# Reordering the start of a fused transformer block: landing order, roots of the first norm, and the split of K's weights

**Profiler page.** One profiled execution on the slowest core, in us unless ns is written; L12 is line 12 of the kernel. 1 busy time (PEld: TensorE's weight loads), 2 busy tenths in 40 slices (PEclk: granted clock), 3 DMA queues, 4 the chain that ended last, 5 costly groups with the idle time before them and its releaser, 6 DMA issues.

```text
span 66.2 us, 1504 instructions; the slowest of 8 cores (65.0 to 66.2 us)
## 1 busy us (share of the span) xinstructions
PE 60.0 (91%) x553; PEld 45.5 (69%) x553; DVE 46.7 (71%) x119; ACT 40.8 (62%) x87; POOL 18.1 (27%) x39
## 2 busy tenths in 40 slices
PE   5995999999999999999999999999987898999800
PEld 2332767667687697876888789889755586977700
DVE  0167495999989597996679929636788648667670
ACT  5300593819959892996929958701968969595010
POOL 4144049999999000720001002000002000003000
PEclk9999999999999999999999999999999999999999
DMA  0788999989899998000000000000000000000001
GB/s 0 213 95 202 239 358 349 329 313 228 147 227 311 314 352 323 31 0 10 0 5 0 0 10 0 0 0 0 0 10 0 0 0 0 0 0 0 0 0 40
DMA packets 2310, 6.79 MB, mean 103 GB/s; under 512 B 256, under 2 KB 768, under 8 KB 2048
## 3 DMA queue, kind: packets, MB, share of 16 engines
q1 hardware_dynamic: 2304, 6.71, 35.7%
HBM read 6.65 MB, written 0.07 MB: 101 GB/s over the span
## 4 chain that ended last, share of the span: by engine, by line
PE 75%; DMA 7%; ACT 5%; DVE 5%; issue 2%; SPq 1%; DVEq 0%; ACTq 0%
PE s_ps L845 10%; PE t_ps L898 9%; DMA nw<-in_all 7%; PE o_ps L783 6%; PE t_ps L818 4%; PE t_ps L872 3%; PE o_ps L872 3%; PE s_ps L909 3%; PE s_ps L898 3%; PE t_ps L783 3%; PE t_ps L819 2%; PE t_ps L821 2%; PE s_ps L756 2%; ACT L465 2%; PE o_ps L1023 2%
## 5 line engine op out<-in xcount | busy, mean ns | idle before, releaser
L403 ACT ACTIVATE prob<-s_ps,negmax 128x512 f32<-128x512 f32 x16 | 11.0, 697 | 1.7 <-DVE negmax L574 1.7
L574 DVE TENSOR_REDUCE negmax<-s_ps 128x1 f32<-128x512 f32 x16 | 10.1, 679 | 0.8 <-PE s_ps L845 0.8
L756 PE MATMUL s_ps<-const-bfloat16-1.0 128*128 128x512 bf16 x17 | 6.7, 532 | 0.8 <-PEq L1111 0.8
L356 POOL COPY rsum<-inverse 128x256 f32<-128x256 f32 x4 | 1.6, 398 | 16.3 <-DVE inverse L580 16.3
L898 PE MATMUL t_ps<-PT,V 128*64 128x128 f32 x96 | 5.9, 276 | 0.0
L898 PEld LDWEIGHTS t_ps<-PT,V 128*64 128x64 f32 x96 | 5.2, 137 | 0.9 <-issue 0.9
L410 ACT COPY PT<-t_ps 128x1024 f32<-128x1024 f32 x3 | 3.0, 1014 | 3.5 <-PE t_ps L872 3.5
L554 DVE TENSOR_TENSOR Klo<-o_ps,Khi 128x512 fp32r<-128x512 f32 x6 | 4.1, 688 | 0.8 <-ACT Khi L394 0.7
L756 PEld LDWEIGHTS s_ps<-const-bfloat16-1.0 128*128 128x128 bf16 x17 | 2.1, 133 | 3.3 <-issue 3.2
L560 DVE COPY V<-t_ps 128x512 f32<-128x512 f32 x6 | 4.0, 688 | 0.2
L394 ACT CAST Khi<-o_ps 128x512 fp32r<-128x512 f32 x6 | 3.6, 597 | 0.6 <-PE o_ps L783 0.5
(11 more groups left out here) (217 smaller groups left out, 157.5 us busy)
## 6 DMA issues: line engine op xcount, KB each, us to landing
context<-in_all SPq DMA_DIRECT2D x1, 1040.0 KB, 10.3
outs<-in_all SPq DMA_DIRECT2D x1, 1024.0 KB, 16.9
cross<-in_all SPq DMA_DIRECT2D x1, 768.0 KB, 12.9
ffn<-in_all SPq DMA_DIRECT2D x1, 768.0 KB, 20.1
wq<-in_all SPq DMA_DIRECT2D x2, 256.0 KB, 5.8
wk<-in_all SPq DMA_DIRECT2D x2, 256.0 KB, 6.2
wv<-in_all SPq DMA_DIRECT2D x2, 256.0 KB, 6.6
fw<-in_all SPq DMA_DIRECT2D x1, 512.0 KB, 18.9
```

The source lines that it names most:

```text
L403: nc.scalar.activation(prob[:, head % 8, :], s_ps[bank], ACT.Exp, bias=negmax[:, head:head + 1], accum_out=psumr[:, head:head + 1]).then_i ...
L574: nc.vector.tensor_reduce(negmax[:, head:head + 1], s_ps[2 * (p % 2) + h], AX_X, ALU.max, negate=True).then_inc(maxed, 1)
L756: mm(bank[:, :], ones[:, 0:P], ones, start=True, stop=True)
```

**Timings so far.**

| what | value |
|---|---|
| device time, 2 runs | 67.7 and 72.95 us, median 70.33 |
| profiled execution: its time, its span | 68.0 us, 66.2 us (core 6; cores 65.0 to 66.2) |
| TensorE busy, share of the span | 60.0 us, 91% |
| VectorE / ScalarE / GpSimd busy | 46.7 / 40.8 / 18.1 us |
| TensorE's share of the chain that ended last | 75% |
| DMA's share of that chain (landing of the norm's weights) | 7% |
| mean granted TensorE clock of the cores | 0.990 to 1.000 |
| start of the first transfer's consumers on core 6 | 3.09 us |
| first turn of two x tiles on the chain (0.22 us), of two more (0.22 us) | 7.41 and 7.84 us |
| ScalarE idle ahead of its first exponential of the softmax | 1.68 us, until 14.71 us |
| one table load of ScalarE | 1283 ns |

**Task.**

```python
def xcond(x, t, context, ...):                       # x (2,512,128), 16 heads of 64
    h1 = adaln(x, t, norm1_w, norm1_b)               # layernorm(x) * (1 + scale) + shift, scale/shift = t @ w + b
    x = mha(h1, h1, wq1, wk1, wv1, wo1, bo1) + x     # self attention over 512 rows
    h2 = adaln(x, t, norm2_w, norm2_b)
    x = mha(h2, context, wq2, wk2, wv2, wo2, bo2) + x
    h3 = adaln(x, t, norm3_w, norm3_b)
    return glu_ff(h3, ff_w1, ff_b1, ff_w2, ff_b2) + x
def ffn(x, ...):                                     # expert 0 alone is weighted 1
    return layernorm(x + relu(x @ w1 + b1) @ w2 + b2) * gamma + beta
x = x + xcond(layernorm(x), cond, ctx, ...)
return x + ffn(layernorm(x), ...)
```

**Change tried.** The norm's weights are requested ahead of x's second pair of tiles. The first norm's roots are taken by ScalarE (`Sqrt`, two tiles at a time) with a reciprocal on VectorE, in place of add, then GpSimd's `pow`; ScalarE so loads the root's table first and the exponential's later, after K's fourth unit. VectorE normalizes the first two tiles before it looks at the second pair, and applies the own tile's modulation ahead of normalizing that pair. TensorE turns the second pair behind Q. GpSimd rounds the first quarter of K's weights, which ScalarE did. The filler matmuls are 9, 2, 2 and 2 where they were 11, 2 and 1.

```diff
-WARM = {"inputs": 11, "modulation": 2, "h1": 1, ...}
+WARM = {"inputs": 9, "modulation": 2, "h1": 2, "keys": 2, ...}
...
             sp.dma_start(early[:, :], piece("x0")).then_inc(x_in[0], 16)
+            sp.dma_start(nw1[:, :], piece("nw1")).then_inc(nw1_in, 16)
             sp.dma_start(x1[:, :], piece("x1")).then_inc(x_in[1], 16)
-            sp.dma_start(nw1[:, :], piece("nw1")).then_inc(nw1_in, 16)
...
-            power(0, N_X, 2)
-            power(1, N_X + 2, 2)
             pool.wait_ge(wk_in[0], 16)
+            nc.gpsimd.tensor_copy(wkhi[:, 0, two_tiles(0)], wk[:, 0, two_tiles(0)]).then_inc(wk_first, 1)
             for k in range(2):
-                pool.wait_ge(wk_act, k + 1)
+                pool.wait_ge((wk_first, wk_act)[k], 1)
                 low_part(wklo, wk, wkhi, wk_lo, 0, two_tiles(k))
...
-            nc.scalar.activation(warm[:, 0:1], half[:, 0:1], ACT.Exp)
+            nc.scalar.activation(warm[:, 0:1], tiny[:, :], ACT.Sqrt)
+            def first_root(k):
+                slots = slice(N_X + 2 * k, N_X + 2 * k + 2)
+                act.wait_ge(aggr_done, N_X + 2 * k + 2)
+                nc.scalar.activation(veps[:, slots], meanvar[:, slots, 1], ACT.Sqrt, bias=tiny2[:, :], scale=1.0 + EPS).then_inc(x_root, 1)
+            first_root(0)
...
+            first_root(1)                      # behind the two activations that give mod
...
             act.wait_ge(wk_in[0], 16)
-            for k in range(2):
-                nc.scalar.copy(wkhi[:, 0, two_tiles(k)], wk[:, 0, two_tiles(k)]).then_inc(wk_act, 1)
+            nc.scalar.copy(wkhi[:, 0, two_tiles(1)], wk[:, 0, two_tiles(1)]).then_inc(wk_act, 1)
...
             high_unit(("K", 3))
+            nc.scalar.activation(warm[:, 2:3], half[:, 0:1], ACT.Exp)
             exp(0, 0)
...
-            for k in range(2):
-                dve.wait_ge(x_in[k], 16)
-                statistics(N_X + 2 * k, x[2 * k:2 * k + 2], 2)
-                add_eps(N_X + 2 * k, 2, 1.0 + EPS, EPS * EPS)
-            for t in range(QT):
-                apply_norm(t // 2, N_X + t, n[:, t, :], x[t])
+            statistics(N_X, x[0:2], 2)
+            first_inverse(0)                   # reciprocal of the root, two columns
+            for t in (0, 1):
+                apply_norm(0, N_X + t, n[:, t, :], x[t])
+            dve.wait_ge(x_in[1], 16)
+            statistics(N_X + 2, x[2:4], 2)
             dve.wait_ge(own_turned, 1)
             dve.wait_ge(mod0_set, 2)
             modulate(h1T[:, 0:P], own_ps[:, 0:P], 0, h1_done)
+            first_inverse(1)
+            for t in (2, 3):
+                apply_norm(1, N_X + t, n[:, t, :], x[t])
...
             keep_clock(s_ps[1], WARM["h1"])
+            do_unit(("Q", 0))
             turn_rows(1).then_inc(turned, 1)
-            do_unit(("Q", 0))
+            keep_clock(s_ps[1], WARM["keys"])
```

More of the change, by code:

```diff
@@ L32 @@
 Y_EARLY = 4
-WARM = {"inputs": 11, "modulation": 2, "h1": 1, "expert's norm": 2, "expert's row": 1}
+WARM = {"inputs": 9, "modulation": 2, "h1": 2, "keys": 2, "expert's norm": 2, "expert's row": 1}
 R_COND, R_NORM, R_FB1, R_EB1 = 0, 1, 7, 15
@@ L78, in two_tiles @@
     return slice(2 * k * P, 2 * (k + 1) * P)
-BLOCKS = {"x0": COLS + 2 * D, "x1": 2 * D, "nw1": 2 * D, "wq0": HALF, "wk0": HALF, "wv0": HALF, "wq1": HALF, "wk1": HALF,
+BLOCKS = {"x0": COLS + 2 * D, "nw1": 2 * D, "x1": 2 * D, "wq0": HALF, "wk0": HALF, "wv0": HALF, "wq1": HALF, "wk1": HALF,
           "wv1": HALF, "context": CTX + 2 * INNER, "cross": INNER + 4 * D, "outs": 2 * PAIRS * D, "fw1": 2 * DFF, "ffn": 3 * DFF}
@@ L96, in sem @@
             return ctx.enter_context(nc.semaphore(name))
-        ident, half, warm = sb("ident", P, P), sb("half", P, QT), sb("warm", P, 7)
+        ident, half, warm = sb("ident", P, P), sb("half", P, QT), sb("warm", P, 8)
         early, x1, nw1 = sb("early", P, COLS + 2 * D), sb("x1", P, 2 * D), sb("nw1", P, 2 * D)
@@ L121, in block_program @@
         veps, rstd = sb("veps", P, 8), sb("rstd", P, 8)
-        xveps, xrstd = sb("xveps", P, 1), sb("xrstd", P, 1)
+        xveps, xrstd, tiny2 = sb("xveps", P, 1), sb("xrstd", P, 1), sb("tiny2", P, 1)
         mod, plus_one = sb("mod", P, 3, 2), sb("plus_one", P, 1)
@@ L192, in block_program @@
         cond_weighted, mod_summed, mod_set = sem("cond_weighted"), sem("mod_summed"), sem("mod_set")
-        stat_done, aggr_done, veps_done, rstd_done = sem("stat_done"), sem("aggr_done"), sem("veps_done"), sem("rstd_done")
+        stat_done, aggr_done, x_root, rstd_done = sem("stat_done"), sem("aggr_done"), sem("x_root"), sem("rstd_done")
         normed, turned, own_turned = sem("normed"), sem("turned"), sem("own_turned")
@@ L197, in block_program @@
         h1_done, h1_hi, h1_lo = sem("h1_done"), sem("h1_hi"), sem("h1_lo")
-        wk_act, wk_hi, wk_lo, wv_hi, wv_lo = sem("wk_act"), sem("wk_hi"), sem("wk_lo"), sem("wv_hi"), sem("wv_lo")
+        wk_first, wk_act, wk_hi, wk_lo, wv_hi, wv_lo = sem("wk_first"), sem("wk_act"), sem("wk_hi"), sem("wk_lo"), sem("wv_hi"), sem("wv_lo")
         unit_done, unit_hi, unit_read, unit_read_act = sem("unit_done"), sem("unit_hi"), sem("unit_read"), sem("unit_read_act")
@@ L294, in _ @@
             nc.gpsimd.memset(tiny[:, :], EPS).then_inc(const_set, 1)
-            pool.wait_ge(const_set, 3)
+            nc.gpsimd.memset(tiny2[:, :], EPS * EPS).then_inc(const_set, 1)
+            pool.wait_ge(const_set, 4)
             nc.gpsimd.affine_select(out=ident[:, :], in_=ident[:, :], compare_op=ALU.not_equal, fill=1.0,
                                     base=0, pattern=[[-1, P]], channel_multiplier=1).then_inc(ident_done, 1)
[L299 to L303, removed]
             def low_part(lo, w, hi, lo_done, j, columns):
@@ L374, in _ @@
         def _(act):
-            act.wait_ge(const_set, 3)
-            nc.scalar.activation(warm[:, 0:1], half[:, 0:1], ACT.Exp)
+            act.wait_ge(const_set, 4)
+            nc.scalar.activation(warm[:, 0:1], tiny[:, :], ACT.Sqrt)
[4 more added lines that the diff above has]
+            first_root(0)
             def load_sqrt(k):
-                nc.scalar.activation(warm[:, k:k + 1], tiny[:, :], ACT.Sqrt)
+                nc.scalar.activation(warm[:, k + 1:k + 2], tiny[:, :], ACT.Sqrt)
             def root(k, slot, eps=tiny):
@@ L464, in _ @@
             nc.scalar.mul(A2[:, 0:8 * CTX], a2_ps[0][:, 0:8 * CTX], SCALE).then_inc(a2_read[0], 1)
-            nc.scalar.activation(warm[:, 6:7], half[:, 0:1], ACT.Exp)
+            nc.scalar.activation(warm[:, 7:8], half[:, 0:1], ACT.Exp)
             act.wait_ge(zero_set, 2)
@@ L511, in statistics, with first_inverse @@
                     nc.vector.bn_aggr(meanvar[:, slot + j, :], stats[:, slot + j, :]).then_inc(aggr_done, 1)
[L513 to L516, removed]
+            def first_inverse(k):
+                slots = slice(N_X + 2 * k, N_X + 2 * k + 2)
+                dve.wait_ge(x_root, k + 1)
+                nc.vector.reciprocal(rstd[:, slots], veps[:, slots]).then_inc(rstd_done, 1)
             def apply_norm(k, slot, dst, src):
@@ L774, in keys_part @@
                     if i < 4:
-                        pe.wait_ge(wk_act, i // 2 + 1)
+                        pe.wait_ge((wk_first, wk_act)[i // 2], 1)
                     else:
```

**Forecast.** Bound by the third transfer (6.13 us) until about 9 us, by TensorE from K on. K 0.3 us later, most of the wait's gain spent on that: +0.1 us against 67.7 to 68.0, so 68.0 us, between 67.1 and 69.5.

**Effect.** The kernel now needs 0.78% more time.

The changed kernel takes 68.33 us (median of 11 runs, 68.16 to 69.81) beside 68.35 us for the kernel before (10 runs, 67.7 to 74.66). The medians agree only because more of the runs of before fell in a slower state; on the fast runs alone the ratio is 1.0078, 95% interval 1.0056 to 1.0101. That is 0.0078 x 67.8 = 0.53 us slower. The profiled execution took 68.51 us.

A forecast was written before the change was run, and what follows sets the result against it.

The forecast's parts named there:

- the sum: Start up to K0's second part: it ends at 10.6 us instead of 10.47, +0.1 us in all.
- Q starts 0.6 us earlier: TensorE's Q: h1T at 7.25 us, hand-overs about 7.3, so Q starts at 7.45 us instead of 8.06.
- K's first matmul starts 2.0 us behind Q: Between Q and K: Q ends at 8.5 us, turn to 8.75, h1hi 0.5, hand-over 0.1, K at about 9.45.
- K's start, 0.3 us later: K's first matmul on TensorE: at about 9.45 us, where Q ended at 9.13 before.
- there TensorE waited some 0.43 us for the weights' low part, and the wait goes: K's first unit: GpSimd's own rounding has the low part ready early; the 0.43 us go mostly on K's later start.
- The later table load is free: ScalarE: the load of 1.28 us and a small exponential fit into its 1.68 us of idleness.
- The way to slower through the lower clock: Gap of 0.6 to 0.9 us ahead of Q: lower clock through first K units, up to 3.5 us; over 2% slower 0.09.

**Why the prediction missed.**

The forecast was no change, 68.0 us with a sum of +0.1 us. The kernel became 0.78% slower, 0.53 us. The time lay in the range; the sum was too small.

- **Main cause: the second pair of tiles is turned behind Q.** With that one edit in the kernel before (on top of GpSimd's rounding, with landing order, roots and VectorE's order as before) the ratio went from 1.0005 to 1.0141, 0.92 us, and the way from Q's start to K's from 1.06 to 2.10 us. In the changed kernel that way is 2.12 us where it was 1.08. The rest of the change gives part of it back: Q starts at 6.88 us in the mean where it starts at 7.47 with the turn alone behind it, and the ratio is 1.0078.
- **Q starts 0.6 us earlier.** Right in size, 0.55 us in the mean, but partly by luck. The prediction put the landing of x's second pair at 6.13 us, h1T at 7.3 and let h1T set Q's start at 7.45. The pair landed at 5.4 us on the profiled slowest core, h1T stood at 6.63 and Q idled 1.01 us until its weights landed at 7.51. Five of eight cores waited for them. These weights land as before (6.7 us in the mean of both kernels), so h1T any earlier can bring nothing there.
- **K's first matmul starts 2.0 us behind Q.** Nearly right: 2.13 us on that core. Its own terms, 8.75 + 0.5 + 0.1, give 9.35 us and not the 9.45 written; the 0.1 without a source made up for terms that were short. Measured were 1.16 us of Q, 0.23 for the turn, 0.57 for h1hi and 0.17 of hand-overs.
- **The first step that failed: K's start, 0.3 us later.** It was 0.49 in the mean (8.51 to 8.99 us): 0.1 from the way behind Q and 0.06 from a Q that came a little less early.
- **The second, and the one that failed as a mechanism: "there TensorE waited some 0.43 us for the weights' low part, and the wait goes".** The size is misread: two matmuls of 0.23 us that take 0.66 leave 0.66 - 2 x 0.23 = 0.20 us. The sum itself counts only these 0.20 (K0's part takes 10.47 - 9.13 = 1.34 us before and 0.45 + 3 x 0.23 = 1.14 after), so the misreading did not move the forecast. What did is that h1lo was priced at nothing. On all eight cores of the changed kernel the wait for the weights' low part is gone and one for h1lo stands in its place: on the slowest core 0.41 us on the chain for a matmul of 0.23, so 0.18 us. K to the first scores went from 3.17 to 3.14 us in the mean. With GpSimd's rounding alone in the old kernel the ratio was 1.0005, so it won nothing there either.
- **The sum.** +0.3 at K's start and -0.2 behind it made the forecast of +0.1. Measured were +0.49 and -0.04, and the first scores came 0.45 us later in the mean of the profiled executions. The two misses are of about the same size.
- **The later table load is free.** Right: ScalarE's first softmax exponential still followed VectorE's row maximum, with 0.17 us of idleness ahead of it, and the rest of the span is 53.9 to 54.0 us on every core as before.
- **The way to slower through the lower clock.** It isn't what made this change slower: every core of the profiled run had Q in 1.13 to 1.16 us. The evidence that the prediction held against it was loose: the kernel before had its gap of 0.77 us ahead of the modulation, not right ahead of Q, and behind eleven fillers. And other kernels with nine fillers did meet it. With the norm's weights put back to third place, Q ran in 1.39 to 1.91 us on five of eight cores and the kernel took 4.0% more than the one before. With the turn put back ahead of Q it took 1.8% more, the slowest core having run all up to its turn at the slower durations. How often that costs the changed kernel itself some tenths was not separated; measured a second time it had a ratio of 1.0155 and five cores with a slow modulation (0.82 to 0.85 us) where the first profile had one.

Undoing the turn inside the changed kernel was not shown to win in time. With the turn ahead of Q and nine fillers the first scores came 0.28 us earlier in the mean, but the slowest core was later. With the turn ahead and eleven fillers four cores at full clock had spans of 65.6 us in the mean against 66.55 for the changed kernel, but no ratio could be taken.

**What to carry to other kernels.**

When one operand of a stage comes early, ask what the stage behind it needs, and put that ahead of the early stage wherever it is ready in time: here 0.23 us of transposes held behind 1.13 us of Q laid ScalarE's 0.57 us bare as well. A wait in a chain is priced by the chain's own time less all the work in it, and then by the operand that comes next: a wait of 0.20 us on the weights gave way to one of 0.18 us on h1lo. Fillers that bridge a landing are best looked at together with it: with nine fillers and the norm's weights in third place the kernel took 4.0% more than the old one with eleven, though no run changed the number of fillers alone.

**What was not expected of the hardware.**

- The moment at which TensorE goes from the lower to the full level differs between cores and runs of one program: the same nine fillers took 3.41 to 4.00 us in one execution of the changed kernel, and the modulation behind them 0.50 to 0.85 us. The Trainium skill, "TensorE: Matmul & The Clock Gate", Part 1: The HAM clock gate, says that the transition varies from run to run since the hardware's watch on activity does not start afresh with the kernel, and gives 426.7 and 215.7 ns between 512-column matmuls at the two levels; these traces agree, with 0.43 and about 0.22 us from one filler to the next.
- The level can be lost at the start: on one core of the kernel with the norm's weights third and nine fillers, the fillers were done in 3.38 us, so partly at full level. Then came 2.42 us of idleness for the norm's weights, and the two fillers behind took 1.01 us again and Q 1.39. The granted clock of 7.30 to 9.50 us is 0.50 there.
- VectorE's subtraction of two 128x256 operands took 0.42 to 0.43 us while GpSimd stood still or only copied, and mostly 0.52 to 1.00 us while GpSimd subtracted. The Trainium skill, "VectorE: DVE Perf Modes", section "Two Vector instructions with no wait between them", says that the second SBUF input of a Vector instruction is read through an interface shared with GpSimd; the longer times agree with that, but no run here takes it apart.
